# Attention over masked rows on eight cores: values of two key tiles in one run, and a third slot of exponentials

## The chip, the cores and the metric

One Trainium2 chip, all 8 cores, two sequences of the batch on each. The time is that of the slowest core, in microseconds (us) on the device. Each core has TensorE (PE), VectorE (DVE), ScalarE (ACT), GpSimd (POOL) and SyncE (SP, which here only issues DMAs).

## The reference

For each of 16 sequences of 512 rows by 512 features: `h = relu(layernorm(x))`, `q, k, v = h W + b`, 16 heads of width 32, then

```python
scores = jnp.einsum('bhqd,bhkd->bhqk', q, k) * scale
scores = jnp.where(mask[:, None] == 0, -jnp.inf, scores)
attn = jax.nn.softmax(scores, axis=-1)
out = jnp.einsum('bhqk,bhkd->bhqd', attn, v)     # then out @ Wo + bo
x = x + out
```

All in fp32; the mask is given as integers (`adj`), one 512 x 512 matrix for each sequence.

## The kernel before

Products of fp32 accuracy are made of split operands: a high part in fp32r and a low part (the rest), three products for each. A core treats its two sequences (b = 0, 1) one after the other, each in four groups of four heads (g), so there are eight groups, u = 4 b + g. A group goes over four key tiles (s) of 128 keys. For each key tile and head (j) TensorE makes a score tile (keys on the partitions, 512 queries along the row), L1072, into one of two banks of PSUM; the mask is added by a first product (L1071) or by a copy of the mask into the bank beforehand (ACT L689, in the last group DVE L870). ScalarE writes the exponential (L683) to one of two slots, `probs[:, s % 2, j, :]`. GpSimd adds the exponentials of the key tiles up in `prob_sum` (L545, L552; VectorE one of them, L851). TensorE multiplies them with v (`values`, L1097, four heads in four column strips of 32) into one bank, and the sums with ones (L1106, the "sums" of the next group). The last group has its sums made on TensorE (L1091).

The maximum of every row of scores is subtracted before the exponential. It is found a whole group ahead: TensorE makes 16 products of the next group (`maximum`, L1041, queries on the partitions) into three banks, VectorE reduces each with the mask (L805) to a column of `top`. TensorE transposes `top` (work item "m", L1020), ScalarE writes its negated high part `top_hi` (L632), VectorE the low part `top_lo` (L822), and SyncE sends the two as rows 96 and 97 under q in the stack (L431); the first score of the next group waits for both. The stacks of q and k for group u + 2 are filled by SyncE with 12 DMAs (`stack`, L422) after the k projection's low part is done (item "k", DVE L815).

Beside this runs other work, placed by the table `WORK` in slots (g, s): projections q, k, v and w (v of the next sequence), transposed rows h and masks b of the next sequence, output tiles o of the sequence before (three parts each, L989), m, and d (sums, logarithm, reciprocal, refined by VectorE, L837 and L841). `steps_of` writes the order of a slot: score 0, the light item m, one product of maxima, score 1, another, VectorE's side work, the parts of an item with products between, scores 2 and 3, what is left. All engines walk the same list; PE places `values` of key tile s - 1 after score 3 of key tile s, and those of the last key tile after score 3 of the next group's first (`VALUES_AFTER = 3`). `MAX_SHARE` and `MAX_FIRST` say how many products of maxima, and from which, stand in each key tile.

`res` holds the masks of sequence 0, Wo, then the residual rows of sequence 0; `x_sb` the rows and masks of sequence 1, then its residual rows. GpSimd scales and splits the attention output two groups later (`normalise`, `attention_lo`); the output projection's bias `bo` is added to the residual by VectorE (`RESIDUAL_BIAS`, `LAST_RESIDUAL_BIAS`, L920 and L925).

## Time and profile before

| | |
|---|---|
| median of 3 runs | 260.98 us (260.68 to 261.6) |
| profiled execution | 262.22 us, span of the slowest core 260.4 us |
| spans of the cores | 252.9 to 260.4 us |
| PE / DVE / ACT / POOL busy | 92% / 65% / 57% / 53% of the span |
| 16 DMA engines | 25.82 MB |

The page is of the slowest core, core 5. Busy shares are means over stages with different limits; the timeline and what ended an engine's idle time show the limit of a stage. Matmul records last longer than the distance between their starts, since matmuls are pipelined: the distance is what one costs.

### The profile page before, as it was taken

What the parts mean: (1) busy time and instruction counts of PE and PEld (TensorE: products, weight loads), DVE (VectorE), ACT (ScalarE), POOL (GpSimd) and SP (SyncE); (2) the same over time, 40 slices, a digit from 0 to 9 for tenths busy, and PEclk for the clock granted to TensorE, in tenths of its full rate; (3) what the DMA queues carried; (4) which work ended last, traced back from release to release, by engine and by line L of the source; (5) the groups of instructions that cost most, each with busy time, mean ns of one, the idle gap of its engine ahead of it and who ended that gap; (6) DMA issues with size and microseconds to landing.
All of it is one profiled execution on the core that took longest, in us unless ns stands there. A gap on an engine that the chain in (4) does not pass through costs nothing.

```text
span 260.4 us, 3920 instructions; the slowest of 8 cores (252.9 to 260.4 us)
## 1 busy us (share of the span) xinstructions
PE 238.8 (92%) x1227; PEld 144.0 (55%) x1227; DVE 168.0 (65%) x381; ACT 149.1 (57%) x262; POOL 138.6 (53%) x110
## 2 busy tenths in 40 slices
PE   7789996889899989988999999999987999898995
PEld 7678774564356535634556556665634465522563
DVE  2785980367678936779874076807788577677444
ACT  1555026365467646846886778476945475774630
POOL 4347300636944990599276807682698166962100
PEclk9999999599999999999999999999999999997999
DMA  7995898502700465054008200559246101110004
GB/s 153 295 317 155 173 210 192 166 0 65 179 4 0 108 145 158 0 137 110 1 0 193 55 0 0 130 120 240 81 107 142 40 0 43 43 40 0 0 3 161
DMA packets 15132, 25.82 MB, mean 99 GB/s; under 512 B 2428, under 2 KB 2696, under 8 KB 15112
## 3 DMA queue, kind: packets, MB, share of 16 engines
q1 hardware_dynamic: 15024, 25.55, 38.7%
q8 instruction: 10, 0.16, 0.3%
q14 instruction: 10, 0.08, 0.2%
q10 hardware_dynamic: 88, 0.02, 0.0%
HBM read 10.75 MB, written 2.10 MB: 49 GB/s over the span
## 4 chain that ended last, share of the span: by engine, by line
PE 47%; SPq 12%; ACT 11%; DMA 9%; DVE 9%; issue 8%; POOL 2%; ACTq 0%; DVEq 0%; POOLq 0%
PE work L989 14%; SPq L422 9%; PE value L1097 7%; PE score L1072 6%; PE max L1041 6%; DMA prob_sum<-in_L_gnn_Wv_dram 5%; DMA stacks<-top_lo 4%; ACT probs L683 4%; PE score L1071 4%; DVE max L805 3%; PE work L1106 2%; POOL wv_lo L559 2%; PE max L1091 2%; DVE work L837 2%; ACT recip L699 1%
## 5 line engine op out<-in xcount | busy, mean ns | idle before, releaser
L805 DVE CUSTOM_DVE_ANT_0 max<-max,mask_q 128x512 f32<-128x512 f32 x128 | 86.8, 709 | 43.9 <-PE max L1041 43.3
L683 ACT ACTIVATE probs<-score 128x512 f32<-128x512 f32 x123 | 70.4, 597 | 52.0 <-PE score L1072 48.2
L552 POOL TENSOR_TENSOR prob_sum<-prob_sum,probs 128x512 f32<-128x512 f32 x49 | 63.6, 1327 | 9.9 <-ACT probs L683 9.6
L1072 PE MATMUL score<-stacks 98*128 98x512 f32 x123 | 62.3, 523 | 0.6 <-DVE score L870 0.5
L1041 PE MATMUL max<-stacks 96*128 96x512 f32 x128 | 52.9, 427 | 4.5 <-DMA stacks<-attn_hi 2.7
L545 POOL TENSOR_TENSOR prob_sum<-probs 128x512 f32<-128x512 f32 x28 | 35.8, 1299 | 38.2 <-ACT recip L639 27.5
L1041 PEld LDWEIGHTS max<-stacks 96*128 96x128 f32 x128 | 24.5, 193 | 24.3 <-DVE top L805 9.4
L1097 PE MATMUL value<-probs,v_sb 128*32 128x512 f32 x256 | 34.9, 618 | 0.0
L1071 PE MATMUL score<-mask_k,identb 128*128 128x512 bf16 x74 | 29.2, 395 | 4.8 <-DMA stacks<-top_lo 2.9
L1072 PEld LDWEIGHTS score<-stacks 98*128 98x128 f32 x123 | 24.4, 198 | 6.5 <-DVE score L870 2.9
L689 ACT CAST score<-mask_k 128x512 f32<-128x512 bf16 x40 | 23.7, 591 | 1.9
L1071 PEld LDWEIGHTS score<-mask_k,identb 128*128 128x128 bf16 x74 | 7.2, 97 | 27.8 <-issue 13.1
L805 DVE DVE_READ_ACCUMULATOR2_ANT top<- 128x1 f32 x128 | 18.0, 141 | 0.0
L624 ACT ACTIVATE parts<-work,bias_cols 128x512 fp32r<-128x512 f32 x14 | 9.6, 689 | 11.2 <-PE work L989 11.1
L528 POOL TENSOR_TENSOR attn_lo<-attn,attn_hi 128x512 fp32r<-128x512 f32 x4 | 5.3, 1326 | 16.7 <-ACT attn_hi L707 16.7
L559 POOL TENSOR_TENSOR wo_lo<-res,wo_hi 128x2048 fp32r<-128x2048 f32 x1 | 4.5, 4518 | 17.1 <-ACT wo_hi L614 17.1
L1097 PEld LDWEIGHTS value<-probs,v_sb 128*32 128x32 f32 x256 | 5.6, 110 | 12.9 <-issue 11.9
L522 POOL TENSOR_TENSOR attn<-attn,newton 128x512 f32<-128x512 f32 x7 | 10.0, 1430 | 4.4 <-DVE newton L841 4.4
L815 DVE SCALAR_TENSOR_TENSOR parts<-work,bias_cols,parts 128x512 fp32r<-128x512 f32 x14 | 10.4, 746 | 1.8 <-ACT parts L624 1.8
L635 ACT COPY v_sb<-work 128x512 f32<-128x512 f32 x7 | 4.1, 585 | 12.6 <-PE work L989 12.6
L822 DVE SCALAR_TENSOR_TENSOR top_lo<-work,top_hi 16x128 fp32r<-16x128 f32 x7 | 2.0, 279 | 13.6 <-ACT top_hi L632 13.6
L989 PE MATMUL work<-h_hi,wq_hi 128*128 128x512 f32 x28 | 8.2, 415 | 1.8 <-DVE h_lo L819 1.3
(147 smaller groups left out, 372.0 us busy)
## 6 DMA issues: line engine op xcount, KB each, us to landing
stacks<-parts SPq DMA_DIRECT2D x84, 128.0 KB, 2.3
x_sb<-in_x_dram SPq DMA_DIRECT2D x12, 256.0 KB, 4.7
stacks<-attn_hi SPq DMA_DIRECT2D x12, 128.0 KB, 7.3
probs<-in_L_gnn_Wq_dram SPq DMA_DIRECT2D x2, 512.0 KB, 8.0
probs<-in_L_gnn_Wk_dram SPq DMA_DIRECT2D x2, 512.0 KB, 10.4
res<-in_adj_dram SPq DMA_DIRECT2D x4, 256.0 KB, 10.9
prob_sum<-in_L_gnn_Wv_dram SPq DMA_DIRECT2D x1, 1024.0 KB, 13.6
res<-in_L_gnn_Wo_dram SPq DMA_DIRECT2D x1, 1024.0 KB, 11.6
```

What stands on the lines that cost most here:

```text
L422: sp.dma_start(stacks[DH * r:DH * (r + 1), slot, :, j, :].bitcast(F32), source[DH * j:DH * (j + 1), pair, :].bitcast(F32)).then_inc(first_ ...
L545: pool.tensor_tensor(prob_sum[:, j, :], probs[:, 0, j, :], probs[:, 1, j, :], ALU.add).then_inc(add_done, 1)
L552: pool.tensor_tensor(prob_sum[:, j, :], prob_sum[:, j, :], probs[:, s % 2, j, :], ALU.add).then_inc(add_done, 1)
L683: act.activation(probs[:, s % 2, j, :], score_bank_of(u, s, j)[:, :], ACT.Exp, scale=SCALE).then_inc(exp_done, 1)
L689: act.copy(score_bank[j % 2][:, :], mask_k[:, s, :]).then_inc(score_seeded, 1)
L805: dve.tensor_tensor_reduce(scores[:, :], scores[:, :], mask_q[:, t, :], 1.0, NEG_MAX, ALU.add, ALU.max, top[:, j * T + t:j * T + t + 1]).t ...
L815: dve.scalar_tensor_tensor(lo[kind], bank_[:, :], bias[kind][:, nth:nth + 1], hi[kind], ALU.add, ALU.subtract).then_inc(split_ready, 1)
L989: mm = pe.matmul(to[:, :], lhs, rhs, start=(n == 0), stop=(n == len(pairs) - 1))
L1041: pe.matmul(max_bank_of(phase, g, n)[:, :], q_stack[0:3 * DH, slot, j, t * P:(t + 1) * P], k_stack[0:3 * DH, slot, j, :], start=True, stop ...
L1071: pe.matmul(to[:, :], identb[:, :], mask_k[:, s, :], start=True, stop=False)
L1072: pe.matmul(to[:, :], k_stack[0:3 * DH + 2, slot, j, s * P:(s + 1) * P], q_stack[0:3 * DH + 2, slot, j, :], start=False, stop=True, skip_g ...
L1097: mm = pe.matmul(value_bank[DH * j:DH * (j + 1), :], v_sb[:, s, h * DH:(h + 1) * DH], probs[:, s % 2, j, :], start=(s == 0), stop=(s == T ...
```

## The change

Groups 1 to 6 are "paired". In these, values of key tiles 0 and 1 are multiplied after the first score of key tile 2, and those of key tiles 2 and 3 after the fourth score of the next group's first key tile. So exponentials stay longer, and a third slot `x` holds a third of them: in `res` for groups 1 to 3, in `x_sb` for groups 4 to 6. The waits of ScalarE before an exponential go by what the slot held before. The residual rows are loaded later, those of sequence 1 in the last group. Further: one product of maxima moves from key tile 1 to key tile 2; each of the two rows of the maxima is sent when it is ready; the seed copy after the first score stands behind `top_hi` where a slot has an m; and the last bias additions move from VectorE to GpSimd.

```diff
-MAX_SHARE = [5, 7, 4, 0]
-MAX_FIRST = [0, 5, 12, 16]
+MAX_SHARE = [5, 6, 5, 0]
+MAX_FIRST = [0, 5, 11, 16]
+PAIR_AFTER = 0
...
+        def paired(u):
+            return 0 < u < B * G - 1
+        def slot_of(u, s):
+            return "0x1"[(u * T + s - T) % 3] if paired(u) else "01"[s % 2]
+        def exps(u, s, j):
+            slot = slot_of(u, s)
+            if slot == "x":
+                return (res if u < G else x_sb)[:, j, :]
+            return probs[:, int(slot), j, :]
...
             def maxima_rows(slot, count):
-                sp.wait_ge(split_ready, count)
-                for r, src in enumerate((top_hi, top_lo)):
+                for r, (src, ready) in enumerate(((top_hi, hi_ready), (top_lo, split_ready))):
+                    sp.wait_ge(ready, count)
...
                         if (g, s) == (0, 3) and not first:
                             sp.wait_ge(mask_ready, T)
+                            sp.wait_ge(value_done, (G - 1) * T + (T - 1))
+                            sp.wait_ge(add_done, (G - 1) * ADDS + 2 * HG)
                             load_residual(b - 1)
-                        if (g, s) == (1, 0) and last:
-                            sp.wait_ge(mask_ready, B * T)
+                        if (g, s) == (3, 0) and last:
+                            sp.wait_ge(value_done, (B * G - 2) * T + (T - 1))
+                            sp.wait_ge(add_done, (B * G - 2) * ADDS + 2 * HG)
                             load_residual(b)
...
+            def last_residual_bias(tiles):
+                pool.wait_ge(last_res_in, T * DMA)
+                pool.wait_ge(bo_in, DMA)
+                for t in tiles:
+                    pool.tensor_tensor(x_sb[:, t, :], x_sb[:, t, :], bo_all[:, :], ALU.add).then_inc(last_res_ready, 1)
+            last_residual_bias(LAST_RESIDUAL_BIAS[0])
             normalise(B * G - 2, G - 2)
             attention_lo(B * G - 2, G - 2)
+            last_residual_bias(LAST_RESIDUAL_BIAS[1])
...
             def exponential(b, g, s, j):
                 u = b * G + g
+                held = held_before(u, s)
                 if j == 0:
-                    wait(act, value_done, u * T + (s - 1))
-                if s == 1 and j in VECTOR_ADDS:
-                    wait(act, vector_add_done, (u - 1) * len(VECTOR_ADDS) + VECTOR_ADDS.index(j) + 1)
-                elif u < B * G - 1 or s < 2:
-                    wait(act, add_done, u * ADDS + {0: 5 + j - ADDS, 1: 9 + j - ADDS, 2: j + 1, 3: j + 1}[s])
+                    if held is not None:
+                        act.wait_ge(value_done, held[0] * T + held[1] + 1)
...
+                elif held is not None and held[0] < B * G - 1:
+                    act.wait_ge(add_done, held[0] * ADDS + j + {0: 1, 1: 1, 2: 5, 3: 9}[held[1]])
...
                                 exponential(b, g, s, what)
+                                light = what == 0 and any(it[1] == "m" for it in items)
+                                if not light:
+                                    seed(b, g, s, what)
...
                             if step == "hi":
                                 item(b, g, s, *what)
+                                if what[1] == "m":
+                                    seed(b, g, s, 0)
...
-                if last and (g, s) in LAST_RESIDUAL_BIAS:
-                    dve.wait_ge(last_res_in, T * DMA)
-                    for t in LAST_RESIDUAL_BIAS[g, s]:
-                        dve.tensor_tensor(x_sb[:, t, :], x_sb[:, t, :], bo_all[:, :], ALU.add).then_inc(last_res_ready, 1)
...
                                 if what == (LAST_VALUES_AFTER[s] if last and g == G - 1 else VALUES_AFTER):
-                                    if s > 0:
+                                    if s > 0 and not paired(u):
                                         values(b, g, s - 1)
-                                    elif u > 0:
-                                        values(b if g > 0 else b - 1, (g - 1) % 4, T - 1)
+                                    if s == 0 and u > 0:
+                                        for done in (T - 2, T - 1) if paired(u - 1) else (T - 1,):
+                                            values(b if g > 0 else b - 1, (g - 1) % 4, done)
+                                if paired(u) and (s, what) == (2, PAIR_AFTER):
+                                    values(b, g, 0)
+                                    values(b, g, 1)
```

ScalarE's prologue sends its two rows of maxima in the same way as SyncE, each when it is ready.

## Rows read from the trace of the kernel before

**Rows 1.** Span and mean granted clock of the slowest core.

```profile
core 5: 260.4 us, clock 0.980
```

**Rows 2.** The waits of all engines: us in total, times, longest.

```profile
PE score L1071 <- DMA stacks<-top_lo: 2.9, 3, 1.5
...
ACT probs L683 <- POOL prob_sum L552: 2.6, 2, 1.3
```

**Rows 3.** PE's timeline: start, length, engine, line, work; in brackets the idle before.

```profile
72.33 0.38 PE L1071 MATMUL score<-mask_k,identb 128*128 128x512 bf16 x1 [0.25 <-issue]
...
121.71 0.39 PE L1071 MATMUL score<-mask_k,identb 128*128 128x512 bf16 x1 [0.19 <-DMA stacks<-top_lo]
...
176.43 0.39 PE L1071 MATMUL score<-mask_k,identb 128*128 128x512 bf16 x1
...
202.00 0.39 PE L1071 MATMUL score<-mask_k,identb 128*128 128x512 bf16 x1 [1.52 <-DMA stacks<-top_lo]
...
227.73 0.39 PE L1071 MATMUL score<-mask_k,identb 128*128 128x512 bf16 x1 [1.17 <-DMA stacks<-top_lo]
...
229.74 0.50 PE L1072 MATMUL work<-stacks 98*128 98x512 f32 x1
```

**Rows 4.** SyncE's queue: start and time of issue.

```profile
173.37 0.58 SPq L431 DMA_DIRECT2D stacks<-top_lo  x1
...
190.63 8.87 SPq L422 DMA_DIRECT2D stacks<-parts  x12
...
200.17 0.57 SPq L431 DMA_DIRECT2D stacks<-top_lo  x1
...
224.18 0.58 SPq L431 DMA_DIRECT2D stacks<-top_lo  x1
```

**Rows 5.** PE's timeline in group 2.

```profile
101.70 1.07 PE L1097 MATMUL value<-probs,v_sb 128*32 128x512 f32 x8
102.59 1.04 PE L1106 MATMUL work<-prob_sum,ones 128*32 128x512 f32 x8
...
109.00 1.07 PE L1097 MATMUL value<-probs,v_sb 128*32 128x512 f32 x8
110.00 0.89 PE L1041 MATMUL max<-stacks 96*128 96x512 f32 x2
```

**Rows 6.** Timeline of all engines around the start of group 4.

```profile
147.70 1.08 ACT L644 ACTIVATE mask_k<-work 128x512 bf16<-128x512 bf16 x2 [0.22 <-PE work L1017]
...
148.35 0.96 PE L989 MATMUL work<-h_hi,wq_hi 128*128 128x512 f32 x3 [0.46 <-ACT mask_k L644]
```

**Rows 7.** PE's timeline, maxima and their transposition, groups 2 and 4.

```profile
114.88 0.49 PE L1041 MATMUL max<-stacks 96*128 96x512 f32 x1
...
116.47 0.27 PE L1020 MATMUL work<-identf,top 128*16 128x128 f32 x1 [0.63 <-DVE top L805]
...
164.63 0.51 PE L1041 MATMUL max<-stacks 96*128 96x512 f32 x1 [0.24 <-DVE top L805]
```

**Rows 8.** ACT's timeline before the start of group 7.

```profile
223.03 0.26 ACT L632 ACTIVATE top_hi<-work 16x128 fp32r<-16x128 f32 x1
```

**Rows 9.** DVE's timeline in groups 6 and 7.

```profile
223.53 3.23 DVE L925 TENSOR_TENSOR x_sb<-x_sb,bo_all 128x512 f32<-128x512 f32 x2
...
238.29 0.69 DVE L841 SCALAR_TENSOR_TENSOR newton<-work,recip 128x512 f32<-128x512 f32 x1
...
244.12 1.28 DVE L925 TENSOR_TENSOR x_sb<-x_sb,bo_all 128x512 f32<-128x512 f32 x2
```

**Rows 10.** POOL's timeline: two sums in group 2.

```profile
106.68 2.53 POOL L545 TENSOR_TENSOR prob_sum<-probs 128x512 f32<-128x512 f32 x2 [9.18 <-ACT recip L639]
```

**Rows 11.** DMA issues of the page: KB each, us to landing.

```profile
x_sb<-in_x_dram SPq DMA_DIRECT2D x12, 256.0 KB, 4.7
```

**Rows 12.** Core 4 by windows: busy times, then granted clock, DMA share, GB/s.

```profile
202.00:206.00 4.00, 4.00 (x17) 1.62 (x16) 2.27 (x6) 2.38 (x4) 0.00 (x0) 0.57 0.00 0
```

**Rows 13.** Core 4, PE's timeline at the start of group 6.

```profile
201.25 0.39 PE L1071 MATMUL score<-mask_k,identb 128*128 128x512 bf16 x1 [1.98 <-DMA stacks<-top_lo]
```

More of the change, by code:

```diff
@@ L91 @@
 RESIDUAL_BIAS = {(1, 1): (0, 1), (1, 3): (2, 3)}
-LAST_RESIDUAL_BIAS = {(2, 3): (0, 1), (3, 3): (2, 3)}
+LAST_RESIDUAL_BIAS = ((0, 1), (2, 3))
 LAST_SEEDED_FROM = 2
@@ L378, in build_kernel, with held_before @@
         last_banks = max_bank[1:] + [last_work_bank, bank_number(B - 1, len(of_batch[B - 1]) + 1)]
+        def paired(u):
[7 more added lines that the diff above has]
+            return probs[:, int(slot), j, :]
+        def held_before(u, s):
+            mine = (slot_of(u, s), slot_of(u, s) == "x" and u < G)
+            held = [(v, r) for v, r in itertools.product(range(B * G), range(T))
+                    if (v, r) < (u, s) and (slot_of(v, r), slot_of(v, r) == "x" and v < G) == mine]
+            return held[-1] if held else None
         def residual(b):
@@ L544, in add_tiles @@
                         wait(pool, log_done, u)
-                        pool.tensor_tensor(prob_sum[:, j, :], probs[:, 0, j, :], probs[:, 1, j, :],
+                        pool.tensor_tensor(prob_sum[:, j, :], exps(u, 0, j), exps(u, 1, j),
                                            ALU.add).then_inc(add_done, 1)
@@ L551, in add_tiles @@
                         pool.wait_ge(add_done, u * ADDS + ((s - 2) * HG + j + 1))
-                        pool.tensor_tensor(prob_sum[:, j, :], prob_sum[:, j, :], probs[:, s % 2, j, :],
+                        pool.tensor_tensor(prob_sum[:, j, :], prob_sum[:, j, :], exps(u, s, j),
                                            ALU.add).then_inc(add_done, 1)
@@ L661, in _ @@
                 if kind == "m":
-                    act.wait_ge(split_ready, splits_before(0))
-                    for r, src in enumerate((top_hi, top_lo)):
+                    for r, (src, ready) in enumerate(((top_hi, hi_ready), (top_lo, split_ready))):
+                        act.wait_ge(ready, splits_before(0))
                         row = 3 * DH + r
@@ L673, in exponential, with seed @@
                 u = b * G + g
+                held = held_before(u, s)
                 if j == 0:
-                    wait(act, value_done, u * T + (s - 1))
-                if s == 1 and j in VECTOR_ADDS:
-                    wait(act, vector_add_done, (u - 1) * len(VECTOR_ADDS) + VECTOR_ADDS.index(j) + 1)
-                elif u < B * G - 1 or s < 2:
-                    wait(act, add_done, u * ADDS + {0: 5 + j - ADDS, 1: 9 + j - ADDS, 2: j + 1, 3: j + 1}[s])
+                    if held is not None:
+                        act.wait_ge(value_done, held[0] * T + held[1] + 1)
+                    elif slot_of(u, s) == "x" and u < G:
+                        act.wait_ge(w_split["o"], 1)
+                    elif slot_of(u, s) == "x":
+                        act.wait_ge(mask_ready, B * T)
+                if held is not None and held[1] == T - 1 and j in VECTOR_ADDS:
+                    act.wait_ge(vector_add_done, held[0] * len(VECTOR_ADDS) + VECTOR_ADDS.index(j) + 1)
+                elif held is not None and held[0] < B * G - 1:
+                    act.wait_ge(add_done, held[0] * ADDS + j + {0: 1, 1: 1, 2: 5, 3: 9}[held[1]])
                 act.wait_ge(score_full, u * SCORES + (s * HG + j + 1))
-                act.activation(probs[:, s % 2, j, :], score_bank_of(u, s, j)[:, :], ACT.Exp,
+                act.activation(exps(u, s, j), score_bank_of(u, s, j)[:, :], ACT.Exp,
                                scale=SCALE).then_inc(exp_done, 1)
+            def seed(b, g, s, j):
                 if j + 2 in seeded(b, g, s):
@@ L850, in add_last_tiles @@
                     wait(dve, later_masked, later_count(u, s))
-                    dve.tensor_tensor(prob_sum[:, j, :], prob_sum[:, j, :], probs[:, s % 2, j, :],
+                    dve.tensor_tensor(prob_sum[:, j, :], prob_sum[:, j, :], exps(u, s, j),
                                       ALU.add).then_inc(vector_add_done, 1)
@@ L856, in mask_later @@
                 dve.wait_ge(exp_done, (b * G + g) * SCORES + (s * HG + j + 1))
-                dve.scalar_tensor_tensor(probs[:, s % 2, j, :], mask_k[:, s, :], -MASKED_EXP * MASKED,
-                                         probs[:, s % 2, j, :], ALU.add, ALU.min).then_inc(later_masked, 1)
+                tile = exps(b * G + g, s, j)
+                dve.scalar_tensor_tensor(tile, mask_k[:, s, :], -MASKED_EXP * MASKED,
+                                         tile, ALU.add, ALU.min).then_inc(later_masked, 1)
             def seed_last(tile):
@@ L1090, in values @@
                     for j in range(HG):
-                        mm = pe.matmul(last_sum_bank[DH * j:DH * (j + 1), :], ones[:, :], probs[:, s % 2, j, :],
+                        mm = pe.matmul(last_sum_bank[DH * j:DH * (j + 1), :], ones[:, :], exps(u, s, j),
                                        start=(s == 0), stop=(s == T - 1))
@@ L1097, in values @@
                     mm = pe.matmul(value_bank[DH * j:DH * (j + 1), :], v_sb[:, s, h * DH:(h + 1) * DH],
-                                   probs[:, s % 2, j, :], start=(s == 0), stop=(s == T - 1))
+                                   exps(u, s, j), start=(s == 0), stop=(s == T - 1))
                 mm.then_inc(value_done, 1)
```

2 lines of the change are left out of this document (1 added, 1 removed).

## The prediction

> **What bounds the kernel now.** I read the cores first [rows 1]: the time is that of the slowest core (core 5, span 260.4 us, in an execution of 262.22 us, so 1.8 us lie around the span; the median of three runs is 260.98). Then the waits in total, longest first [rows 2]: the starts that wait for the row of maxima cost TensorE 2.9 us, and hardly anything else holds it for long. It is 92% busy, and still it is not the only bound, and I went through the timeline group by group. I count groups as u = 0 to 7 (four per batch), and write V(u,s) for the value products of key tile s, S(u,s,j) for the score of head j.
>
> Where a group starts, S(u,0,0) is the first score, and the idle time before it says what was late [rows 3]. Groups 3, 6 and 7 start on the landing of the row of maxima (top_lo), groups 4 and 5 start with no idle time: TensorE itself is the bound there. The rows of maxima are late for a reason that SyncE's queue shows [rows 4]: behind the lower part of k (VectorE, L815) SyncE issues 12 stack copies, 8.87 us in group 5, and only then the two rows: 190.63 + 8.87, two issues, top_lo at 200.17, first score 1.83 later at 202.00. So in the groups that make a k and have no v, w or b work (0, 1, 2, 5) the period is a **loop**: first score, TensorE's work up to the k projection, ACT and VectorE's k parts, twelve issues, the rows, next first score. TensorE's work at the end of such a group, after the k projection, lies beside the queue and is free; its work at the start of the group is in the loop.
>
> **The change, part by part.**
>
> *Cost of a run of value products* [rows 5]. V followed by the sums takes 102.59 - 101.70 = 0.89; V alone 110.00 - 109.00 = 1.00, and with the longer steps into and out of it (0.1 each by my reading of the starts around it) 1.2. So a V joined to another narrow run costs 0.89 instead of 1.2: 0.3 saved. Two joints in each of six groups are 12 x 0.3 = 3.6 us of TensorE, if TensorE were the bound all along. Without the steps the saving is 0.11 each, 1.3 in all; I take 0.3, from the same rows. The Trainium skill (TensorEngine Tiling, Key Properties) says that a change of tiling mode drains TensorE; the trace agrees in kind, with these 0.3 us, and a dearer drain would only add to the gain.
>
> *V(u-1,2) goes from the end of one group to the start of the next.* It stood after S(u-1,3,3); now it stands with V(u-1,3) before the sums of group u. Sums, ScalarE's logarithm and reciprocal, VectorE's two refining steps, and the k projection all come behind it.
> - Group 2 (takes V(1,2)): the loop gets 0.89 longer. At its end V(2,2) is gone, but there TensorE waited anyway. **+0.9**. Group 5 likewise: **+0.9**.
> - Group 1 takes nothing in (group 0 keeps its order): **0**.
> - Group 3 is TensorE's. In: V(2,2), +0.89. First joint -0.3. Out: V(3,2), 1.2, but the next group's first projection needs a bank that ScalarE empties: the mask copy at 147.70 came behind two exponentials, and TensorE began at 148.35 after 0.46 idle [rows 6]. With V(3,2) gone ScalarE still has to do the exponentials, which fill the time to 147.5; only 0.25 is won. With a longer wait for the maxima (+0.3, next part): **+0.65**.
> - Group 4: +0.89, joint -0.3, V(4,2) out -1.2, its wait of 0.24 at 164.63 for VectorE [rows 7] gone since two V now stand before the maxima, longer wait for the maxima +0.5: **-0.3**. SyncE's rows (173.37 [rows 4]) come 0.9 later, 174.25 + 1.83 to landing = 176.1, just before TensorE's 176.43 - 0.3. If they are last, this is up to +0.5.
>
> *One product of maxima from key tile 1 to key tile 2.* The transposition of the maxima (L1020) needs the last of them reduced. Before, product 15 stood alone behind a V: 114.88 to 116.47 is 1.6, of which TensorE idled 0.63 [rows 7]. Now 14 and 15 stand back to back before S(u,3,0) where the group has no other work, and VectorE needs about 0.65 for each (two instructions at 0.7 and 0.14 that overlap): about 0.5 more idle. In groups 1, 2 and 5 this lies beside SyncE's queue, free. In group 0 the start of group 1 is a tie of TensorE and SyncE (0.25 idle at 72.33 [rows 3]): +0.6 less 0.25 = **+0.35**. In groups 3, 4, 6 it is counted where they stand (0.3 to 0.5, since a value or mask step lies between, or one score less).
>
> *The third slot.* It takes away waits of the exponentials for GpSimd's sums. The waits add up to 2.6 us in two places [rows 2], and where I followed one of them the score itself had ended only 0.1 before the exponential began; so it was not on the path. **0**. New in its place: writing into res and x_sb costs what probs costs, and both are free by then (the masks were converted long before): 0, bound 0.3.
>
> *Group 6 and the last group.* In group 6 the rows are late by the transposition, not by SyncE's queue. V(5,2) in, less one joint and one wait, more idle before the transposition: +1.0 at the transposition. Then top_hi no longer waits behind the seed copy (0.53, it started at 223.03 [rows 8]), it is issued without waiting for top_lo, and the top_lo issue (224.18 [rows 4]) comes at 223.65: -0.5 at the first score of group 7. But group 7 now has V(6,2) and V(6,3), 1.9 us, before its third score (229.74 [rows 3]): 227.2 + 0.9 + 1.9 = 230.0, +0.3, and ScalarE is dense from there. **+0.2**. Where SyncE's twelve issues are last the early hi row gives nothing; in the prologue it may give 0.2 (the tiny first issue leaves earlier): **-0.2**.
>
> *The residual's bias moves to GpSimd.* VectorE had 3.23 us for two tiles at 223.53 and 1.28 for two at 244.12 [rows 9]. The first pair delayed the last output addition and the seeds of group 7; on core 5 TensorE was then behind two value runs anyway, so 0 here, and up to 1 on cores where the third or fourth score of group 7 waited. On GpSimd the four tiles cost about 1.27 each (2.53 for two sums [rows 10]). The first two wait for the load that SyncE now issues in group 7 after V(6,2): 229.3 + 2.0 of issue + 4.7 of landing [rows 11] = 236, done by 238.6, just ahead of the normalisation that waits for newton (238.29 + 0.69 [rows 9]). Cover 0.4; ScalarE's use of it is 3.5 us later, so **0**. The Trainium skill (SBUF — State Buffer, Who interferes with whom) says that a VectorE instruction with two SBUF inputs contends with a GpSimd one that reads SBUF. The rows fit that: 1.6 a tile while GpSimd was adding, 0.64 when it was not.
>
> **Sum** on the trace of before: 0.35 + 0 + 0.9 + 0.65 - 0.3 + 0.9 + 0.2 - 0.2 = +2.5 us. On the median of 260.98 that is 263.5.
>
> **Rivals.**
> 1. *The clock falls while TensorE waits at the end of group 5* (slower still). TensorE's own work ends 0.89 - 0.3 - 0.24 + 0.5 - 1.2 = 0.35 earlier and the rows come 0.9 later, so the idle of 1.52 becomes 2.7 us on core 5. On core 4 a wait of 1.98 was followed by a granted clock of 0.57 over 4 us (most of it at the lower level, 1.2 GHz), a loss of 0.43 x 4 = 1.7 us [rows 12, 13]; there the wait would be 3.1. Against it: other cores idled there too and kept their clock (core 5 itself, 1.52). The Trainium skill (TensorE: Matmul & The Clock Gate, summary table) also has it that gaps between bursts bring the clock down. If the slowest core pays it: 263.5 + 1.7 = 265.2.
> 2. *The loop is not lengthened* (no change): the k parts are held by something else, for example VectorE's own row of maxima, so that V(u-1,2) in front hides. Then groups 2 and 5 give 0 and the sum is +0.7: 261.7.
> 3. *TensorE's order decides everywhere* (faster): if SyncE's queue has slack that I don't see, V(u,2) leaving a group's end pays in full. Then 12 joints give 3.6, four waits for VectorE 0.9, rows and seeds 0.5, against 3.3 for the longer waits before the transposition: -1.7, 259.3; with those waits hidden too, 257. It decides from the point where the top_lo issue comes earlier than the end of TensorE's work in groups 2 and 5. For it: TensorE is 92% busy and the saving is real work. Against it: 1.52 us of idle at group 6's start.
>
> **Chances.** Forecast 0.40; rival 1 0.18; rival 2 0.15; rival 3 0.27. About 0.3% (0.8 us) is what a measurement of this kernel can tell from no change, so slower 0.58, same 0.15, faster 0.27. The range leaves out the fast half of rival 3 and anything past rival 1 by over 1 us (several cores' drops adding up): 259.0 to 266.0. Forecast and rival 1 alone: 262.3 to 265.8.
>
> **What the profile after would show.** Value runs of 16 matmuls in about 1.9 us; key tile 2 of each middle group with one behind its first score. The top_lo issue of groups 2 and 5 later by 0.9, counted from the group's own first score; idle before the first score of group 3 over 1.5 and of group 6 over 2.5 us; idle before the transposition near 1.1 instead of 0.63; VectorE without the 3.23 us pair; group 7's third score behind values, not behind a seed. The prediction is wrong if the loop from first score to k's lower part does not grow, or if groups 3 and 4 together get shorter.

## The result, and the profile after

The changed kernel takes 267.41 us (median of 4, 265.84 to 271.6), the one before 261.03 beside it (260.68 to 261.6). Some executions had one die at a lower clock than the other; the ratio leaves them out: **1.0198, 95% interval 1.0157 to 1.0239**, 5.2 us slower. I had forecast 2.5 us slower, with a range that ends at 266.0. The direction came out as forecast, the size is out by a factor of two, and the time lies outside the range.

The cores of the changed kernel (span, mean granted clock), in an execution of 266.65 us:

```profile
core 0: 264.0 us, clock 0.981
core 1: 256.6 us, clock 0.993
core 2: 256.0 us, clock 0.999
core 3: 263.0 us, clock 0.974
core 4: 260.2 us, clock 0.987
core 5: 263.6 us, clock 0.980
core 6: 264.8 us, clock 0.968
core 7: 260.0 us, clock 0.980
```

They are 8.8 us apart, and the order of the spans is nearly that of the clocks: core 2 kept its clock and needs 256.0, no more than a core of the kernel before (252.9 to 260.4); core 6 has the lowest and is the slowest. So there are two things to look for, one that all cores pay and one that only some do.

I cut the trace into groups: from the start of a group's first exponential to that of the next, from ScalarE's timeline (in us, median of 8 cores; for groups 3 and 6 of the changed kernel also the least and the most). All lengths of groups below are taken so.

| group | 0 | 1 | 2 | 3 | 4 | 5 | 6 |
|---|---|---|---|---|---|---|---|
| before | 23.9 | 25.7 | 24.4 | 27.9 | 26.8 | 25.1 | 25.6 |
| after | 22.5 | 24.9 | 25.4 | 30.3 (28.8 to 31.2) | 26.7 | 26.6 | 26.5 (25.7 to 28.2) |

Groups 2, 3, 5 and 6 grew, 4 did not, 0 and 1 got shorter, and what the cores differ by lies in groups 3 and 6. First the loop. SyncE's queue on core 5, the rows of maxima at the end of group 5 (before: [rows 4]):

```profile
203.99 0.58 SPq L454 DMA_DIRECT2D stacks<-top_hi  x1
204.61 0.57 SPq L454 DMA_DIRECT2D stacks<-top_lo  x1
```

and TensorE on the same core: the first score of group 5, the transposition, the first score of group 6.

```profile
180.01 0.39 PE L1116 MATMUL score<-mask_k,identb 128*128 128x512 bf16 x1
...
199.85 0.27 PE L1065 MATMUL work<-identf,top 128*16 128x128 f32 x1 [1.04 <-DVE top L854]
...
206.44 0.39 PE L1116 MATMUL score<-mask_k,identb 128*128 128x512 bf16 x1 [2.66 <-DMA stacks<-top_lo]
```

From the first score of group 5 to the issue of top_lo it was 200.17 - 176.43 = 23.74 before [rows 3, 4]; now it is 204.61 - 180.01 = 24.60. That is the 0.86 of one value run, as forecast, and the idle time before group 6 went from 1.52 to 2.66 (forecast 2.7).

Now what only some cores pay. At the start of group 3 a product of maxima stands ahead of the first score and waits for the stacks. In the kernel before (core 5) and in the changed one (core 2, which kept its clock):

```profile
121.02 0.50 PE L1041 MATMUL max<-stacks 96*128 96x512 f32 x1 [0.36 <-DMA stacks<-parts]
```
```profile
116.40 0.50 PE L1086 MATMUL max<-stacks 96*128 96x512 f32 x1 [1.70 <-DMA stacks<-parts]
```

and core 6 of the changed kernel, which did not:

```profile
119.22 0.79 PE L1086 MATMUL max<-stacks 96*128 96x512 f32 x1 [1.72 <-DMA stacks<-parts]
119.99 0.61 PE L1116 MATMUL score<-mask_k,identb 128*128 128x512 bf16 x1
120.04 0.99 PE L1117 MATMUL score<-stacks 98*128 98x512 f32 x1
...
122.56 1.91 PE L1034 MATMUL work<-h_lo,wq_hi 128*128 128x512 f32 x4
```

and the windows around it and around the start of group 6, where the first score came after 3.12 us of idle time (columns as in [rows 12]: after the busy times of the five engines, the granted clock):

```profile
118.00:120.00 2.00, 0.78 (x2) 0.30 (x3) 2.00 (x2) 0.51 (x1) 2.00 (x3) 0.81 0.34 78
120.00:126.00 6.00, 6.00 (x16) 4.34 (x16) 3.76 (x10) 2.37 (x4) 2.93 (x2) 0.50 0.00 0
...
204.00:206.00 2.00, 0.82 (x2) 0.66 (x3) 0.42 (x1) 0.00 (x0) 1.54 (x1) 0.64 0.37 136
206.00:210.00 4.00, 4.00 (x10) 1.76 (x8) 2.08 (x5) 1.79 (x3) 0.00 (x0) 0.50 0.00 0
```

A score takes 0.99 instead of 0.59, and only 16 matmuls fall into 6 us: TensorE is at its lower level (1.2 GHz) right after an idle time of 1.7 us at the end of group 2 and again after 3.1 us at the end of group 5. Group 3 is 31.18 long on this core against 28.84 on core 2, group 6 is 28.12 against 25.71: 2.3 and 2.4 us. Seven of the eight cores pay in group 3 (1.3 to 2.3), four in group 6 (1.6 to 2.5). The length of the wait alone does not say which. Where group 3 starts, the clock fell on seven cores with waits of 1.56 to 1.72 and held on core 2 with 1.70; where group 6 starts, it fell on core 3 with 2.53 and held on core 5 with 2.66. The Trainium skill (TensorE: Matmul & The Clock Gate, Why this matters for your kernels) has it that gaps between bursts bring the clock down. This trace agrees on core 6, at 0.50 after 1.72 and 3.12 us, and shows on cores 2 and 5 that such gaps do not always do it.

### The profile page after: what moved, and what is told of

It is laid out like the page before. It is cut to its first block, busy times and chain, and to the rows that moved or that the text cites. A ratio compares the mean times of both kernels' runs of the same rounds, so it can differ in the third digit from the quotient of the medians.

```text
span 264.8 us, 3904 instructions; the slowest of 8 cores (256.0 to 264.8 us)
## 1 busy us (share of the span) xinstructions
PE 237.6 (90%) x1213; PEld 148.4 (56%) x1227; DVE 168.6 (64%) x377; ACT 148.4 (56%) x262; POOL 143.7 (54%) x114
## 4 chain that ended last, share of the span: by engine, by line
PE 63%; ACT 10%; DVE 8%; SPq 7%; DMA 6%; issue 4%; ACTq 0%; DVEq 0%
PE work L1034 20%; PE value L1142 10%; PE score L1117 9%; PE max L1086 9%; SPq L445 6%; PE score L1116 4%; DMA probs<-in_L_gnn_Wq_dram 3%; ACT probs L724 3%; PE work L1151 2%; DVE mask_q L844 2%; DVE max L854 2%; DMA stacks<-top_lo 2%; PE max L1136 2%; DVE work L886 1%; PE score L1034 1%
## 5 line engine op out<-in xcount | busy, mean ns | idle before, releaser
L854 DVE CUSTOM_DVE_ANT_0 max<-max,mask_q 128x512 f32<-128x512 f32 x128 | 87.9, 705 | 53.3 <-PE max L1086 52.7
L724 ACT ACTIVATE probs<-score 128x512 f32<-128x512 f32 x91 | 52.2, 597 | 40.2 <-PE score L1117 39.3
L1117 PE MATMUL score<-stacks 98*128 98x512 f32 x123 | 64.3, 534 | 1.7 <-ACT probs L724 0.6
L578 POOL TENSOR_TENSOR prob_sum<-prob_sum,probs 128x512 f32<-128x512 f32 x35 | 44.5, 1293 | 5.5 <-ACT probs L724 5.2
L1086 PEld LDWEIGHTS max<-stacks 96*128 96x128 f32 x128 | 25.4, 199 | 16.9 <-DVE top L854 6.8
L1116 PE MATMUL score<-mask_k,identb 128*128 128x512 bf16 x60 | 24.8, 413 | 6.4 <-DMA stacks<-top_lo 3.8
L1117 PEld LDWEIGHTS score<-stacks 98*128 98x128 f32 x123 | 24.9, 202 | 5.5 <-issue 2.5
L1142 PE MATMUL value<-probs,v_sb 128*32 128x512 f32 x192 | 25.2, 613 | 0.0
L571 POOL TENSOR_TENSOR prob_sum<-probs 128x512 f32<-128x512 f32 x12 | 15.2, 1285 | 18.4 <-ACT recip L674 13.9
L724 ACT ACTIVATE x_sb<-score 128x512 f32<-128x512 f32 x16 | 9.1, 594 | 8.0 <-PE score L1117 8.0
L724 ACT ACTIVATE res<-score 128x512 f32<-128x512 f32 x16 | 9.1, 597 | 5.8 <-PE score L1117 4.3
## 6 DMA issues: line engine op xcount, KB each, us to landing
x_sb<-in_x_dram SPq DMA_DIRECT2D x12, 256.0 KB, 3.6
res<-in_adj_dram SPq DMA_DIRECT2D x4, 256.0 KB, 10.2
```

The lines of the kernel that those rows point to most:

```text
L571: pool.tensor_tensor(prob_sum[:, j, :], exps(u, 0, j), exps(u, 1, j), ALU.add).then_inc(add_done, 1)
L578: pool.tensor_tensor(prob_sum[:, j, :], prob_sum[:, j, :], exps(u, s, j), ALU.add).then_inc(add_done, 1)
L724: act.activation(exps(u, s, j), score_bank_of(u, s, j)[:, :], ACT.Exp, scale=SCALE).then_inc(exp_done, 1)
L854: dve.tensor_tensor_reduce(scores[:, :], scores[:, :], mask_q[:, t, :], 1.0, NEG_MAX, ALU.add, ALU.max, top[:, j * T + t:j * T + t + 1]).t ...
L1086: pe.matmul(max_bank_of(phase, g, n)[:, :], q_stack[0:3 * DH, slot, j, t * P:(t + 1) * P], k_stack[0:3 * DH, slot, j, :], start=True, stop ...
L1116: pe.matmul(to[:, :], identb[:, :], mask_k[:, s, :], start=True, stop=False)
```

## The experiments

Ratios are to the kernel before, run beside each on the same chip.

**1. Value tile 2 back.** The changed kernel, with V(u,2) behind the last score of its own group again:

```diff
-for done in (T - 2, T - 1) if paired(u - 1) else (T - 1,):
-    values(b if g > 0 else b - 1, (g - 1) % 4, done)
+values(b if g > 0 else b - 1, (g - 1) % 4, T - 1)
...
+if s == T - 1 and paired(u):
+    values(b, g, T - 2)
```

> The changed kernel with the values of key tile 2 put back behind the fourth score of key tile 3; tiles 0 and 1 still in one run. Theory (loop and idle): these values lengthen the loop of groups 2 and 5 and empty the end of the groups. So the periods of groups 2 and 5 fall from 25.4 and 26.4 to 24.4 and about 25.2 us, TensorE's idle before the first score of group 6 from 2.6-3.1 to 1.5-2 us, the half clock at the start of group 3 goes on most cores, and the time comes to 260 to 262 us. Rival (the longer wait before the transposition of the maxima, or the third slot, costs it): the time stays above 264.5 us.

Measured: 0.993 (0.9892 to 0.9967), so 2.7% between this kernel and the changed one. Groups 2 and 5 are back at 24.4 and 24.5, group 3 is 28.3 and group 6 24.84 on every core: no fall of the clock. This one move is the whole loss, and a part more. It holds both the longer loop and the longer waits; the next kernel separates them.

**2. Filled idle time.** The changed kernel, with six unread products at the end of group 2 and nine at the end of group 5, into a bank that is free then.

```diff
+FILL = {(3, 0): (1, 6), (6, 0): (0, 9)}
...
+for _ in range(products):
+    pe.matmul(max_bank_of(phase, g + 1, 2)[:, :], identb[:, :], mask_k[:, 0, :], start=True, stop=True)
```

> The changed kernel with products nobody reads in TensorE's idle at the ends of groups 2 (6 of them) and 5 (9 of them), into a bank of maxima that is free. Theory (the fall of the clock is a result of the idle, and is over half of the loss): no half clock at the starts of groups 3 and 6, period of group 3 from 30.2 to 28.9 us and of group 6 to 25.7 us on every core, time 262.5 to 264 us. Rival (the falls of the clock come by themselves, or lie beside other waits): no change against the changed kernel, 266 us.

Measured: 1.0017 (0.9975 to 1.006). Group 3 is now 28.83 to 28.86 and group 6 25.71 on all eight cores, while groups 2 and 5 keep their longer loop (25.3, 25.6). Core 6, TensorE's timeline at the end of group 2 (the first row holds the last five of the six products), and the windows of the same places as above:

```profile
118.69 1.24 PE L1213 MATMUL max<-mask_k,identb 128*128 128x512 bf16 x5
120.39 0.50 PE L1087 MATMUL max<-stacks 96*128 96x512 f32 x1 [0.46 <-DMA stacks<-parts]
```
```profile
122.00:128.00 6.00, 6.00 (x40) 3.19 (x38) 4.29 (x12) 5.08 (x9) 2.29 (x3) 1.00 0.00 0
...
207.00:211.00 4.00, 4.00 (x21) 2.19 (x22) 2.82 (x8) 1.69 (x4) 0.00 (x0) 1.00 0.00 0
```

The added work does nothing but keep TensorE busy, and 1.8% of the time, 4.7 us, is gone. So of the 5.2 us lost, the fall of the clock is 4.7, which is also what core 6 lost in groups 3 and 6 (2.3 + 2.4). Everything else in the change comes to 0.4 us in sum, with an interval from -0.7 to +1.6: no loss that can be told from none.

**3 to 5. The other parts undone one at a time in the changed kernel.** The product of maxima back in key tile 1; the rows of maxima and the seed in their old order; V(u,0) and V(u,1) in their old places.

```diff
-MAX_SHARE = [5, 6, 5, 0]
-MAX_FIRST = [0, 5, 11, 16]
+MAX_SHARE = [5, 7, 4, 0]
+MAX_FIRST = [0, 5, 12, 16]
```

> The changed kernel with 7 and 4 products of maxima in key tiles 1 and 2 as before. Theory: the idle before the transposition falls from 1.04 to about 0.6 us or less in the groups without other work; this is free in groups 1, 2 and 5 but leaves the end of group 2 less idle; time 0.3 to 1.5 us below the changed kernel. Rival (this one product is the cause of the loss): time back at 261 us.

Measured: 1.0228 (1.0122 to 1.0335). Group 4 is longer by 1.05 (27.77), group 6 by 1.3 even at its least (26.97 against 25.7). By my step both should have been shorter. In total it cannot be told from the changed kernel, and it did not get faster.

```diff
-for r, (src, ready) in enumerate(((top_hi, hi_ready), (top_lo, split_ready))):
-    sp.wait_ge(ready, count)
+sp.wait_ge(split_ready, count)
+for r, src in enumerate((top_hi, top_lo)):
...
-light = what == 0 and any(it[1] == "m" for it in items)
-if not light:
-    seed(b, g, s, what)
+seed(b, g, s, what)
...
```

> The changed kernel with both rows of the maxima sent together when the low part is ready, and the seed copy ahead of top_hi, as before. Theory: top_hi of group 6 comes 0.5 us later; but SyncE's two slow issues (1.8 us instead of 0.6) that fell on top_hi of group 4 and top_lo of group 6 move to other DMAs, as its instructions before them change; the two cancel within 0.7 us. Rival (these edits are a gain of 0.5 us or more, as I forecast): the time rises by 0.5 us or more.

Measured: 1.0219 (1.011 to 1.0329), the intervals overlap with the changed kernel's: no effect that can be told.

```diff
-if s > 0 and not paired(u):
+if s > 0 and (not paired(u) or s < T - 1):
     values(b, g, s - 1)
...
-if paired(u) and (s, what) == (2, PAIR_AFTER):
-    values(b, g, 0)
-    values(b, g, 1)
```

> The changed kernel with the values of key tiles 0 and 1 back in their old places (behind the fourth scores of tiles 1 and 2), those of 2 and 3 still in one run. Theory (a joint is worth 0.3 us where TensorE is the bound): the periods of groups 3 and 4 grow by 0.3 us each against 28.85 and 26.7 (undisturbed clock), nothing in groups 1, 2 and 5; time within 1 us of the changed kernel, 265.5 to 267 us. Rival (these values ahead of the maxima are what delays VectorE and so costs the loss): the time falls under 264 us.

Measured: 1.0048 (1.0011 to 1.0085). Faster than the changed kernel by 1.5%: group 1 24.4 (24.9), group 4 26.3 (26.7), group 6 25.24 (25.7), each about 0.45 less, where I had the joint as a gain. At the start of group 3 the clock fell on five cores. On two of them, 0 and 3, it fell for longest (0.892 over the group) and group 3 is 31.5. On the other three (0.946 to 0.965) it is 29.25 to 29.70, as on the three that kept their clock (29.49 to 29.69): there the fall seems to be hidden behind something else, which makes group 3 longer than the 28.84 of core 2. Experiments 9 to 16 show what.

**6. The moved product alone, in the kernel before.**

> The kernel before with 6 and 5 products of maxima in key tiles 1 and 2, nothing else changed. Theory (my prediction's step): the idle before the transposition grows from 0.63 to about 1.05 us in groups 0, 1, 2 and 5, groups 3 and 4 keep 27.9 and 26.8 us since the values of tile 1 stand between; time 0 to 0.5 us above before. Rival (the share is a gain of its own, as its undoing in the changed kernel cost 1 us in group 4): periods of groups 3 and 4 fall by 0.5 us or more.

Measured: 0.9909 (0.987 to 0.9947), faster. Group 4 26.04 on all cores (-0.74), group 6 24.38 (-1.2 by the medians, -0.54 against the least core of the kernel before, 24.92), group 3 29.1 (+1.2).

**7 and 8. Rows, seed and bias in the kernel before**, without and with five unread products in group 0.

> The kernel before with two parts of the change alone: the last bias additions on GpSimd, and top_hi ahead of the seed copy with each row sent when ready. No third slot, values and products of maxima as before. Theory: group 6 falls from 25.5 to about 24.9 us and the start of group 7 no longer waits for seeds (0.4 to 1.35 us on four cores); groups 3 and 4 keep 27.9 and 26.8 us; time 259.5 to 260.5 us against 261. Rival (the gain of the kernel with the values of tile 2 put back came from the joint of tiles 0 and 1): no gain, 261 us.

> The kernel of the run before this one with 5 products nobody reads in TensorE's wait ahead of the first product of maxima in group 0, to keep its clock there. Theory: the half clock that some cores show at 47 to 55 or 55 to 72 us goes; as the time is that of the slowest core, 0.5 to 1.5 us less than without them. Rival (that clock falls for the long stretch before, not for this wait): no change, or up to 1.2 us more on cores that did not wait.

Measured: 7 was 266.96 in the median of four (261.52 to 277.89), too scattered for a ratio; 8 was 0.994 (0.9897 to 0.9982). In both, groups 3 to 5 are those of the kernel before, and group 6 is 24.95 (25.6): the early hi row shortens it a little. The fall of the clock near the start of group 0, which cores 0, 3 and 5 of the kernel before show, is on no core in 8; in 17, with the same products, it is on one.

**9 to 12. Taking the parts apart further.** 9 is 6 with group 3 left at the old share; 10 is the changed kernel with all value runs in their old places; 11 is 9 with rows, seed and bias; 12 is the changed kernel with share, rows, seed and the joint of tiles 0 and 1 undone, so that V(u,2)'s move is left, with the third slot and the bias.

```diff
+share = MAX_SHARE_3 if u == 3 else MAX_SHARE
+products = list(range(sum(share[:s]), sum(share[:s + 1])))
```

> Kernel before with one edit: the product of maxima goes from key tile 1 to key tile 2 in every group but group 3, which keeps its 5, 7 and 4. With the move in every group, group 3 grew by 1.2 us and groups 4 and 6 shrank by 0.75 and 1.1, ratio 0.991. Theory (the move costs only where group 3's k item of the next batch stands between): group 3 back at 27.9, group 4 at about 26.1 and group 6 at 24.4, so another 1.1 us less: ratio 0.985 to 0.988. Rival (group 3's loss and group 4's gain are the same work, shifted over the border): group 4 back at 26.8 as well, ratio 0.990 to 0.993. My step as predicted (the move costs 0.3 to 0.5 in groups 4 and 6): ratio 1.002 or more.

> Kernel after with every value run in its old place (the values of tiles 0, 1 and 2); slot, share, rows and bias stay. To be set beside the kernel that has only value tile 2 in its old place (0.993 of before), from which it differs by the joint of value tiles 0 and 1 alone, now without any fall of the clock. My step as predicted (the joint saves 0.3 in each group that TensorE bounds: 3, 4, 6): slower than that kernel, 0.996 or more. Rival (the joint costs 0.45 in groups 1, 4 and 6 and saves 0.65 in group 3): 0.989 to 0.992, group 4 at 26.3, group 6 at 24.4, group 3 at 28.9.

> Kernel before with the parts of the change that did not cost: the product of maxima moved in every group but 3, each row of maxima sent when its own part is ready, its seed behind the row's split, the bias on GpSimd. If these add up: 0.5 us less than the kernel with the share alone (group 6 at 24.4 or below, the last group without VectorE's 3.23 us pair): ratio 0.982 to 0.987. Rival (rows and bias are hidden, as predicted): the same as the share alone, within 0.002 of it.

> Kernel after with the share, the rows and seeds, and value tiles 0 and 1 put back: left are value tile 2's move into the next group, the third slot and the bias. Theory (loop): groups 2 and 5 at 25.2 to 25.6 and 25.5 to 26.4, 0.9 more than before; group 3 28.0 to 28.5 where the clock holds; group 6 26.3 or more (the share's gain of 1.1 is gone). Ratio 1.005 to 1.010, and up to 1.02 if the clock also falls at the start of group 3 on the slowest cores. Rival (the loss of the loop needs the share or the joint of tiles 0 and 1 beside it): groups 2 and 5 at 24.4 and 25.0, ratio 1.000 or less.

Measured: 9 0.9976 (0.9938 to 1.0013), 10 0.993 (0.9894 to 0.9967), 11 0.9947 (0.9912 to 0.9981), 12 1.0146 (1.0098 to 1.0194).

In 9 group 3 did not come back to 27.9: it is 29.4 to 29.6 on seven cores, and 27.88 on core 3. So my idea that the share cost something in group 3 fell. 12 shows the loop without the other parts: group 2 25.6, group 5 25.5; at the start of group 3 the clock fell on all eight cores; group 6 is 27.1, with the clock down at its start on three cores and at its end on three others, and 25.8 on the two that kept it. 10 against 1 is the joint of tiles 0 and 1 alone: the two are equal in total, but with the joint group 4 is 27.06 against 26.04, group 6 24.84 against 24.38, group 1 25.8 against 25.3, and group 3 28.3 against 29.0. On the other side stands group 5, 24.45 against 25.35, where 10 has slow issues of SyncE (last section) and 1 hardly any, and group 3 is not the joint's gain either: on core 1 of 10, whose mask conversion is not a long one (below), it is 27.46, and so 0.8 less than with the joint. In place of the saved steps there is a new wait. Core 2 of the changed kernel, TensorE in group 4:

```profile
150.30 1.06 PE L1142 MATMUL value<-res,v_sb 128*32 128x512 f32 x8
151.18 1.04 PE L1142 MATMUL value<-probs,v_sb 128*32 128x512 f32 x8
...
159.18 0.38 PE L1116 MATMUL score<-mask_k,identb 128*128 128x512 bf16 x1 [0.41 <-ACT x_sb L724]
159.73 1.07 PE L1142 MATMUL value<-probs,v_sb 128*32 128x512 f32 x8
160.61 1.04 PE L1142 MATMUL value<-x_sb,v_sb 128*32 128x512 f32 x8
...
167.31 0.38 PE L1116 MATMUL score<-mask_k,identb 128*128 128x512 bf16 x1 [0.56 <-ACT probs L724]
```

The two rows with a wait are the first scores of key tiles 2 and 3. Each needs a bank that ScalarE's exponential of an earlier score empties, and comes right behind the last two scores of its tile. The value run stood between them, 1 us in which ScalarE caught up; where it is taken out, TensorE waits 0.41 and 0.56. These 0.97 are the whole 1.02 by which group 4 is longer with the joint; of a saving nothing is to be seen. In 6, which has no joint, TensorE waits for nobody in group 4.

**What makes group 3 long.** The two kinds of core in 9, VectorE's L796, which turns the second batch's mask into mask_q in group 2 (durations in ns: least, median, most); first core 1 (group 3: 29.63), then core 3 (27.88):

```profile
L796 DVE TENSOR_SCALAR mask_q<-x_sb x4: 413/414/6343, 111.1 to 118.0; 128x512 bf16<-128x512 int32 x4
```
```profile
L796 DVE TENSOR_SCALAR mask_q<-x_sb x4: 1365/1498/1505, 111.3 to 115.4; 128x512 bf16<-128x512 int32 x4
```

The same four instructions take 5.6 us on core 3 and 7.35 on core 1, where one of them takes 6.34, as long as five of GpSimd's sums go on beside it, and the other three 0.41 each once those are over. The maxima of group 3 need that mask and its VectorE; TensorE's timeline of core 1 in 6 shows who waits for it:

```profile
120.66 0.50 PE L1041 MATMUL max<-stacks 96*128 96x512 f32 x1 [1.41 <-DVE top L805]
```

In the kernel before the conversion takes 5.6 on all cores, in the changed one 4.85, in 5 and 6 7.35 on all. The Trainium skill (SBUF — State Buffer, Who interferes with whom) says that a VectorE instruction in its two-port mode and GpSimd exclude each other for a whole instruction; the rows fit that (0.41 alone, 1.5 between two sums), but the 6.34 is five sums long and not one.

**13 to 15. The start of the conversion moved by 0.2 us** with one short unread VectorE instruction ahead of it: in 6, in 10, and in 5 with the fillers of 2.

```diff
+if b == 1:
+    dve.bn_stats(unread[:, :], identf[:, :])
```

> Kernel before with the moved product of maxima and one added VectorE instruction (statistics of 128 columns, unread, some 0.2 us) ahead of the conversion of the second batch's mask. Without it that conversion starts 0.15 to 0.19 us after one of GpSimd's sums and takes 7.35 us, one of its four instructions 6.34. Theory (the start against GpSimd's sum decides): with the start 0.2 later the conversion takes 5.6 us as in the kernel before, group 3 27.4 to 27.7 instead of 28.9 to 29.2, and the ratio goes from 0.991 to about 0.985. Rival (the share itself makes group 3 longer): group 3 stays at 28.9 or more, 0.991.

> Kernel after with all value runs in their old places and the same added VectorE instruction. Theory: conversion 5.6 us on every core (7.35 on seven of eight without it), group 3 at 27.5, the other groups unchanged (4 at 26.04, 6 at 24.38); ratio 0.985 to 0.988 against 0.993. Rival: no change, 0.993.

> Kernel after with value tiles 0 and 1 in their old places, the unread products that bridge TensorE's idle time at the ends of groups 2 and 5, and the added VectorE instruction: value tile 2's move alone is left of the value moves, without the clock's fall and without the 6.34 us conversion. Theory: against the kernel with all values back, groups 2 and 5 longer by 0.9 (25.2, 25.5 to 26.4), group 6 by 0.9 (25.25), group 3 by 0.6 (28.0 to 28.3), group 4 by 0.3 at most (26.2 to 26.6): 3 us or more, ratio 0.997 to 1.001. Rival (with clock and conversion out of the way the move costs nothing, its loop hides): ratio 0.985 to 0.990.

Measured: 13 0.9957 (0.9913 to 1.0002), 14 0.9906 (0.9867 to 0.9946), 15 1.002 (0.9981 to 1.006). The conversion still takes 7.1 us or more on all cores but core 7 of 14. My theory that its start against a GpSimd sum decides is refuted: cores 1 and 7 of 14 both start it 0.39 after a sum has begun, and it takes 7.12 on the one and 5.44 on the other. What it costs is shown by the two cores where it is short beside seven where it is long, core 7 of 14 (5.44, group 3 27.48) and core 1 of 10 (5.62, 27.46), against 29.0 to 29.2 on the others. 15 against 14 is the price of V(u,2)'s move with the clock held and the conversion equal: 1.1%, 3 us; group 2 +0.9, group 3 +0.6, group 4 +0.3, group 5 +1.0, group 6 +0.9, less 0.8 in group 1.

**16. The conversion left out** (in 6; the second batch is masked with the first one's mask).

> Kernel before with the moved product of maxima, and the conversion of the second batch's mask left out: four short unread statistics stand in its place, so the second batch is masked with the first one's mask. If the conversion is what delays group 3: the idle time of 1.4 us before the third product of maxima of group 3 is gone, group 3 at 27.5 or less on every core (28.9 to 29.2 with it), group 4 at 26.04, and the ratio 0.983 to 0.987. Rival (the share itself lengthens group 3): 28.5 or more, ratio 0.990.

Measured: 0.9875 (0.9836 to 0.9913); group 3 27.47 or 27.48 on all eight cores, less than the 27.9 before, and the same as with a conversion of 5.4 to 5.6. The share costs group 3 nothing; the conversion does where it takes 7.35, and costs nothing where it is short.

**17. The parts that pay, together in the kernel before:** moved product, rows, seed, bias, and five unread products in group 0.

> Kernel before with the moved product of maxima in every group, the rows of maxima each sent when ready with the seed behind, the bias on GpSimd, and five unread products in the idle time of group 0 (so that the clock holds there). If the parts add up: 0.985 to 0.989. If rows, bias and clock are hidden: 0.991, as with the share alone.

Measured: 0.9862 (0.9805 to 0.992), 259.1 us in the median: 1.4% faster than the kernel before and 3.3% faster than the changed one, without any value run moved and without the third slot. That the parts add up is not shown: the interval reaches the 0.9909 of the moved product alone (6). 10 has the same parts and the third slot beside them, and its groups 2, 4 and 6 are equal to these within 0.01 us (24.39, 26.04, 24.38): the slot by itself costs these groups nothing and gives them nothing.

## Why the prediction was wrong, step by step

The step that failed is the account of TensorE's clock. The sum had it at nothing; I had it as rival 1, at the end of group 5, for 1.7 us and a chance of 0.18, on the ground that other cores idled there and kept their clock. It fell at two places, and the slowest core paid both: 2.3 us in group 3 and 2.4 in group 6. The end of group 2 stands in no rival. I had priced the longer loop there (+0.9) and said of V(2,2) at its end only that "TensorE waited anyway"; that the wait grows there too, from 0.36 to 1.6 or 1.7, and that a longer wait is itself a risk, was not carried over from group 5. Filling the idle time gives 4.7 of the 5.2 us back.

The sum of the other terms failed with it. With the idle time filled (2) the change costs 0.4 us, at most 1.6, and not the 2.5 that I added up. The loop was right; the joint and the moved product were not. So "slower" came true by the clock, which the sum left out: as far as the +2.5 goes, the direction was luck. The sign that I had named (the prediction is wrong if the loop does not grow, or if groups 3 and 4 together get shorter) did not show, since neither half of it looks at the clock.

- **Loop to the rows of maxima, +0.9 in groups 2 and 5:** right. 0.86 by SyncE's rows, 24.4 to 25.3 in group 2, 0.9 and 1.0 in 15 against 14. Rival 2 is out.
- **Group 1, 0:** it got 0.8 shorter (25.7 to 24.9), where I had no term; 0.8 again in 15 against 14. A part is a slow issue of SyncE, which the kernel before has in this group on all cores (below) and the changed one has where nobody waits for it. But on core 0 of 10, which has no slow issue there, TensorE waits for nobody where group 2 starts, and the group is 24.98, against 24.38 to 24.49 in 15. So without the slow issue group 1 ended on TensorE, and V(1,2)'s leaving was worth some 0.5, by this one core.
- **Joint of two value runs, -0.3 each:** wrong for tiles 0 and 1. I counted the steps saved and not the bank that the run left time for: waits of 0.41 and 0.56 in group 4, +1.0 there and +0.46 in group 6 with V(u,2) in its old place (1 against 10), and 0.4 to 0.5 in groups 1, 4 and 6 in the changed kernel itself (5). No run shows the joint of tiles 2 and 3 by itself.
- **Group 3, +0.65:** core 2, with the clock held, shows +0.93 (28.84 against 27.91); V(2,2)'s move alone gives +0.6 (15 against 14). The mask conversion changed under it without my having it on the list: 4.85 for 5.6.
- **Group 4, -0.3:** -0.1, from two errors that cancel: V(u,2)'s move +0.3 (15 against 14), the joint +0.4 (5) where I had a gain, the product -0.74 (6) where I had a cost.
- **The moved product, +0.3 to +0.5 in groups 3, 4 and 6:** wrong in sign. The wait before the transposition did grow from 0.63 to 1.04, as forecast, but in groups 0, 1, 2 and 5 (in group 1 to 1.53, and to 1.04 in 5 and 6, without the joint); in 3, 4 and 6 that wait is 0 before and after, because a value or mask step stands between. I noted that step and let it reduce the cost, not cancel it. And one product fewer in key tile 1 took away a wait for VectorE there (0.24 at 164.63 [rows 7]) and most likely the slack of the two maxima that stood back to back ahead of it (0.99 for the pair at 162.22, 0.50 for the one left in 6): -0.74 in group 4. In group 0, forecast +0.35, the step may be right: where nothing else disturbs it, the group is 22.05 to 22.07 with the old share (3, 7, 8; once 21.75, in the kernel before), and 22.44 to 22.46 on six cores of the changed kernel. The median fell all the same (23.9 to 22.5), since three cores of the kernel before have a slow top_lo issue at its end (1.26 to 1.83) and three a fall of the clock in it.
- **Third slot, 0; rows in the prologue, -0.2:** nothing in these runs speaks against them. 10 beside 17 fits a slot that costs nothing; no run has the rows in the prologue by themselves.
- **Group 6, +0.2 with the last group:** the start of group 7 comes 0.8 later between the least disturbed cores (24.92 and 25.70), where I had 0.5. It is V(5,2) (+0.86 by 15 against 14), the joint (+0.46) and less the product (-0.54): near in size, by terms of which two have the wrong sign.
- **Bias on GpSimd, 0:** nothing speaks against it, and no run has it alone. With rows and seed it takes 0.3 off the last stretch (from group 7's first exponential to the end, the least over the cores: 30.08 in 9, 29.80 in 11). The pair of 3.23 us is gone [rows 9]; core 6 of the changed kernel has instead

```profile
240.90 2.50 POOL L625 TENSOR_TENSOR x_sb<-x_sb,bo_all 128x512 f32<-128x512 f32 x2 [0.20 <-DMA x_sb<-in_x_dram]
...
251.00 2.50 POOL L625 TENSOR_TENSOR x_sb<-x_sb,bo_all 128x512 f32<-128x512 f32 x2
```

1.25 a tile (forecast 1.27), two tiles at 240.9 instead of 236, on the slowest core.

Rival 3, the fast one, fell: the loop of SyncE's rows decides in groups 2 and 5. So one mechanism of the sum was right, the loop; its terms of groups 4 and 6 came near by errors that cancel; and the loss itself comes from one that I saw at one place out of two and left out of the sum.

## What to carry to other kernels

Idle time of TensorE at a group's end is no free place that may grow: before you take work out of it, ask how long the wait becomes, at every place where it does and not only at the worst, and what the clock does after it. Here 3.6 us of unread products (1.47 and 2.12 on core 6 of 2), laid where TensorE had nothing to do, bought back 4.7. Before you join two short runs, ask what another engine did in the time of the one that you take away; and before you price a moved step by one group's wait, look up that wait in each group by itself.

## What the hardware showed that I had not expected

- Four identical VectorE conversions beside the same GpSimd sums take 5.6 us on one core and 7.35 on another, one of them 6.34 (413/414/6343 against 1365/1498/1505 ns above). It is nearly always the same way within one kernel and turns with edits far from it. It was short on one core of 24 in 5, 6 and 10, and on one of 24, another, with the start moved by 0.2 us (13 to 15); what turns it is open.
- The clock fell after a wait of 1.98 on core 4 of the kernel before and held on core 6 after one of 2.10 at the same place; in the changed kernel it held after 2.66 (core 5) and fell after 2.53 (core 3). What decides between such cores is open.
- Single DMA issues of SyncE take 1.2 to 2.1 us instead of 0.58, at about the same place of the queue on most cores. Of the changed kernel, core 6, at the start of group 4:

```profile
174.47 1.78 SPq L454 DMA_DIRECT2D stacks<-top_hi  x1
176.30 0.59 SPq L454 DMA_DIRECT2D stacks<-top_lo  x1
```

  In the kernel before one such issue (1.23 to 1.92) lies among the stack copies of group 1; in the changed one it lies where nobody waits for it. Another lies in group 5 of the changed kernel on all cores (1.34 to 2.09), and that group is 26.6 there against 25.6 in 2, where the longest is 1.0. Such issues move with edits that leave SyncE's list of issues as it is. Their cause is open too.
